# Tanh for the sigmoids and paired logarithms in the scan stage of a mixture-of-experts and Mamba block

## The chip, the core and the metric

The kernel runs on one core of a Trainium2 chip, as one launch. The metric is the time on the device in microseconds (us); before the change it is 2516.98 us, the median of three runs (2516.44 to 2519.33). Engines are called as the profile calls them: PE (matmuls), DVE (VectorE), ACT (ScalarE), POOL (GpSimd), SP (the queue that issues most DMAs).

## What is computed

The input is one sequence of 4096 rows of 256 numbers, all float32. Three layers follow each other:

```
x = x + 0.5 * moe(layernorm(x))          # 8 experts, top 2, and one shared expert
x = x + mamba(layernorm(x))              # the scan stage, below
x = x + 0.5 * moe(layernorm(x))

def mamba(x):
    h = rmsnorm(x, norm1_w)
    z = (h @ in_w) * sigmoid(h @ gate_w)                 # 512 channels
    dt = softplus(z @ dt_w + dt_b)                       # per row and channel
    B, C = split(z @ bc_w)                               # 16 states each
    state[n] = exp(dt * A[n]) * state[n] + (dt * z) * B[n]   # along the rows
    y = sum over n of C[n] * state[n], plus z * Dp
    x = x + y @ out_w
    hn = rmsnorm(x, ffn_norm_w)
    return x + (silu(hn @ fg_w) * (hn @ fu_w)) @ fd_w    # hidden size 704
```

Only the middle layer, the scan stage, is touched by the change.

## The kernel before

The three layers are three phases with a barrier between them: `moe` with the tag a, `mamba` with the tag b (names in the profile begin with b_), `moe` with the tag c. In the trace the scan stage lies from about 618 to 1898 us.

The scan stage cuts the 4096 rows into 8 chunks of 512. A chunk has 64 units: 16 states times 4 blocks of 128 channels. In unit u ACT makes the decay (`decay`, L1182: exp of dt times A, into one of two PSUM banks dA), POOL makes the input (`input_of_scan`, L1053: dtz times the broadcast row of B, into one of four SBUF buffers dB), DVE runs the scan over the 512 rows (L1445), PE turns the states of an earlier unit (L1215) and DVE weighs them by C and adds them to acc (`weigh`, L1457 and L1460). ACT's decay runs one unit ahead of the scan and waits for the scan before the last one, since there are two banks. POOL runs three units ahead and waits for the scan four units before its own.

All other work of a chunk is laid into these 64 slots by the table `AT`, which says in which slot each piece is issued. An engine works through its slots in order. `front` is the work on the next chunk (layer norm, rms norm, the products in and gate, z, B and C, dt and its softplus), `back` that on the chunk before (out product, rms norm, the feed-forward part). Within a slot the orders are: on ACT decay, the kept state, front, back; on POOL input, front, softplus, back; on DVE scan, back, weigh, front. So a DVE operation of front comes behind the slot's weigh, one of back directly behind the slot's scan. Chunk 0's own front has nothing beside it: it is the prologue, about 618 to 679 us. The last chunk's back is the epilogue, about 1838 to 1898 us. In these two, softplus is on DVE (prologue) and there are no scans.

Four pieces are touched by the change:

- **The gate.** For each of the 4 blocks ACT computes the sigmoid as exp(-ln(1 + exp(-x))), three activations (L1111, L1115, L1118) in slots of their own, and DVE multiplies with the in product (L1398, z).
- **The feed-forward part.** For each of 6 blocks (the last has 64 channels): the same three activations on the gate product (L1164, L1171, L1174), a copy of the up product from PSUM to the SBUF tile ff on ACT (L1168), and on DVE ff times the gate product from PSUM (L1432), then ff times the sigmoid eB, both in SBUF (L1436).
- **Softplus of dt.** For each of 4 blocks ACT computes |v|, relu(v), e = exp(-|v|) (L1124, L1125, L1127, slot `dt_exp`), then in slot `dt_log` ln(1 + e) and 1 + e (L1133, L1135). DVE computes the rounding error of 1 + e from eo and ea, both in SBUF (L1403, slot `dt_low`). POOL adds the logarithm to dt (L954), takes the error off (L958) and multiplies by z (L962).
- **The activation tables.** ACT loads one table set at the start of the stage, `natural_log_exp_and_others` (L1077), which has exp and ln. It loads no other until the next phase.

## Time and profile before

| | |
|---|---|
| median of 3 runs | 2516.98 us |
| the profiled execution | 2518.06 us on the device, span 2516.3 us |
| busy in the span | PE 85%, DVE 60%, ACT 45%, POOL 53% |
| scan stage | about 618 to 1898 us |
| of it, chunks of 64 units with the scan | about 679 to 1836 us |

The profile is of one execution. A line of a group view names the line of the code, the engine, the operation, what is written and read, how often it ran, its busy time and mean duration, and the idle time of its engine just before it with what ended it. A line of the timeline gives start and duration in us; consecutive instructions of one kind are put together with their count. Two consecutive instructions of DVE or ACT overlap by some hundredths of a us in the records, so that the distance from one start to the next is a little less than the duration.

### The profile page before, as it was taken

To read this page: it belongs to the slowest core of one execution; us is meant where nothing else is said; L and a number is where in the kernel's file an instruction comes from. 1 tells how busy PE (TensorE), PEld (TensorE's weight loads), DVE (VectorE), ACT (ScalarE), POOL (GpSimd) and SP (SyncE) were. 2 spreads that over 40 slices of the span, in tenths; PEclk is the share of its full clock that TensorE was granted. 3 is DMA by queue.
4 is the path that set the end of the run, shared out by engine and by line. 5 is a ranking of instruction groups with operands and counts; after the bars stand their busy time and mean duration, and the time that the engine had idled before them with its cause. 6 is when DMAs were issued, how large, how long until landed. Compare 5 with 4: busy or idle time off the path is not lost. (4 is left out here: it accounts for less than half of the span.)

```text
span 2516.3 us, 37617 instructions
## 1 busy us (share of the span) xinstructions
PE 2140.0 (85%) x11316; PEld 1587.2 (63%) x11317; DVE 1512.1 (60%) x2254; ACT 1135.9 (45%) x1854; POOL 1337.9 (53%) x1102
## 2 busy tenths in 40 slices
PE   7999999996576787868878787786686999999998
PEld 5558999995243545445454544444354657999997
DVE  4412222222499999998999999999934422222222
ACT  2113444543455574655656465564531113444443
POOL 1174444443268676775867667686501074444443
PEclk9999999998777798998979899998897999999999
DMA  4414232233011101111111111011005413222222
GB/s 167 155 52 142 47 48 48 46 49 71 26 41 40 38 30 43 43 47 35 31 51 30 47 39 47 27 34 48 25 17 167 159 51 96 46 48 48 47 49 36
DMA packets 95582, 145.26 MB, mean 58 GB/s; under 512 B 14657, under 2 KB 70657, under 8 KB 93025
## 3 DMA queue, kind: packets, MB, share of 16 engines
q1 hardware_dynamic: 64032, 106.28, 13.0%
q0 software_dynamic: 31424, 37.53, 9.2%
q8 instruction: 52, 0.85, 0.1%
q14 instruction: 74, 0.60, 0.1%
HBM read 103.12 MB, written 40.65 MB: 57 GB/s over the span
## 5 line engine op out<-in xcount | busy, mean ns | idle before, releaser
L1053 POOL TENSOR_TENSOR b_dB<-b_dtz,b_Bn 128x512 f32<-128x512 f32 x512 | 673.6, 1321 | 321.2 <-DVE b_h L1445 262.4
L1445 DVE TENSOR_TENSOR_SCAN b_h<-b_dA,b_state,b_dB 128x512 f32<-128x512 f32 x512 | 649.3, 1269 | 10.7 <-ACT b_dA L1182 5.2
L1215 PE MATMUL b_pH<-const,b_h 128*128 128x128 f32 x2048 | 356.8, 305 | 272.0 <-DVE b_acc L1460 217.7
L1215 PEld LDWEIGHTS b_pH<-const,b_h 128*128 128x128 f32 x2048 | 258.8, 155 | 455.8 <-issue 199.7
L1182 ACT ACTIVATE b_dA<-b_dt,b_negA 128x512 f32<-128x512 f32 x512 | 352.1, 689 | 430.1 <-DVE b_h L1445 426.1
L1460 DVE SCALAR_TENSOR_TENSOR b_acc<-b_pH,b_C,b_acc 128x512 f32<-128x512 f32 x480 | 349.0, 727 | 23.6 <-PE b_pH L1215 23.4
L339 POOL DMA_INDIRECT x<-a_ys,a_slot_ids x71 | 112.5, 1585 | 150.9 <-DVE a_ys L728 134.4
L339 POOL DMA_INDIRECT out<-c_ys,c_slot_ids x71 | 112.4, 1583 | 150.9 <-DVE c_ys L728 136.4
L390 ACT ACTIVATE c_x_all<-Wc 128x1024 f32 x142 | 149.9, 1057 | 77.0 <-PE c_pU L514 32.9
L390 ACT ACTIVATE a_x_all<-Wa 128x1024 f32 x142 | 149.9, 1057 | 76.9 <-PE a_pU L514 35.3
L523 PE MATMUL a_pY<-Wa,a_hT 128*128 x568 | 134.5, 380 | 0.8 <-DVE a_ys L728 0.8
L523 PE MATMUL c_pY<-Wc,c_hT 128*128 x568 | 134.5, 380 | 0.8 <-DVE c_ys L728 0.8
L1252 PE MATMUL b_pF<-b_z,w_dt_w 128*128 128x512 f32 x256 | 122.5, 606 | 0.4 <-DVE b_C L1406 0.4
L523 PEld LDWEIGHTS a_pY<-Wa,a_hT 128*128 128x128 f32 x568 | 102.4, 190 | 12.2 <-issue 1.2
L523 PEld LDWEIGHTS c_pY<-Wc,c_hT 128*128 128x128 f32 x568 | 102.4, 190 | 12.2 <-issue 1.2
L331 POOL DMA_INDIRECT c_xs<-normed_c,c_slot_ids x71 | 69.4, 978 | 73.0 <-PE c_pC L501 71.1
L331 POOL DMA_INDIRECT a_xs<-normed_a,a_slot_ids x71 | 69.4, 978 | 73.0 <-PE a_pC L501 71.1
L1316 PE MATMUL b_pK<-b_fd_w,b_ff 128*128 128x256 f32 x320 | 88.5, 414 | 2.6 <-DVE b_ff L1436 2.6
L1306 PE MATMUL b_pK<-b_hnT,b_fg_w 128*128 128x512 f32 (+1 forms) x180 | 90.0, 625 | 0.8 <-ACT b_hnT L1157 0.8
L711 DVE TENSOR_TENSOR a_hT<-a_sg,a_pU 128x512 f32<-128x512 f32 x36 | 24.7, 687 | 109.0 <-PE a_pU L514 109.0
L711 DVE TENSOR_TENSOR c_hT<-c_sg,c_pU 128x512 f32<-128x512 f32 x36 | 24.7, 687 | 109.0 <-PE c_pU L514 109.0
L711 DVE TENSOR_TENSOR a_hT<-a_sg,a_pV 128x512 f32<-128x512 f32 x35 | 24.0, 687 | 103.2 <-PE a_pV L514 103.2
(282 smaller groups left out, 4011.0 us busy)
## 6 DMA issues: line engine op xcount, KB each, us to landing
b_Bn<-b_rows SPq DMA_DIRECT2D x128, 256.0 KB, 3.3
Wa<-moe SPq DMA_DIRECT2D x8, 1536.0 KB, 7.4
Wc<-moe SPq DMA_DIRECT2D x8, 1536.0 KB, 6.9
...
```

The source lines that it names most:

```text
L331: nc.gpsimd.indirect_dma_start(out=xs[:, i % 2, :], out_offset=None, in_=normed, in_offset=bass.IndirectOffsetOnAxis(ap=slot_ids[:, i:i + ...
L339: nc.gpsimd.indirect_dma_start(out=dst, out_offset=bass.IndirectOffsetOnAxis(ap=slot_ids[:, i:i + 1], axis=0), in_=ys[:, i % 2, :], in_off ...
L390: nc.scalar.activation(staged[:, q, half * UP:(half + 1) * UP], Wf[:, bass.ds(e * EXPERT + half * UP, UP)], ACT.Copy).then_inc(R["staged"], 1)
L523: last = nc.tensor.matmul(pY[:, 0:D], hT[:, q, k * P:(k + 1) * P], expert(e, 2 * UP + k * D, D), start=(k == 0), stop=(k == HC - 1))
L1053: g.tensor_tensor(dB[:, u % B_BUFS, :], dtz[:, q, k, :], Bn[:, n % 2, :], ALU.mult).then_inc(s_dB, 1)
L1182: a.activation(dA[u % A_BANKS][:, :], dt[:, q, k, :], ACT.Exp, scale=negA[:, k * N + n:k * N + n + 1]).then_inc(s_dA, 1)
L1215: last = t_.transpose(bank[:, i * P:(i + 1) * P], part, ident)
L1252: last = t_.matmul(pF[DT_BANK[b]][:, :], w["dt_w"][:, d, b * P:(b + 1) * P], z[:, q, d, :], start=(d == 0), stop=(d == EB - 1))
L1306: last = t_.matmul(back_bank(bank, b, alone)[0:m, :], w[name][:, d, b * P:b * P + m], hnT[:, d, :], start=(d == 0), stop=(d == DC - 1))
L1316: last = t_.matmul(pK[t // 2][:, (t % 2) * D:(t % 2 + 1) * D], ff[0:m, b, t * P:(t + 1) * P], rhs, start=(b == 0), stop=(b == FB - 1))
L1445: v_.tensor_tensor_scan(h[:, n % H_BUFS, k, :], dA[u % A_BANKS][:, :], dB[:, u % B_BUFS, :], initial=state[:, n, k:k + 1], op0=ALU.mult, o ...
L1460: v_.scalar_tensor_tensor(acc[:, t, :], pH[v % HT_BANKS][:, :], C_n, acc[:, t, :], op0=ALU.mult, op1=ALU.add).then_inc(s_acc, 1)
```

## The change

- The sigmoid is replaced by a tanh: x * sigmoid(x) = h * (1 + tanh(h)) with h = x/2. The two norm weights are halved once at the start (`half1`, `half2`), so that the gate and the in product come out halved: one activation (tanh) and, on DVE, (tanh + 1) times the halved product, a SCALAR_TENSOR_TENSOR in place of a TENSOR_TENSOR. For z, (1 + tanh(g/2)) * (in/2) is in * sigmoid(g).
- In the feed-forward part ACT has one activation per block (tanh) in place of four. DVE computes (tanh + 1) times the gate product (one input in PSUM), then multiplies by the up product, which it reads from PSUM. Since both products are halved, what is added at the end is doubled in x2.
- The table set at the start is `exp_and_others`, which has exp and tanh but not ln. The logarithms are issued two blocks at a time, in slots 48 and 57, and the compiler puts a table load before each pair and another before the next exp. ea and eo have two buffers each, el is gone, the logarithm is written over ea.
- Of softplus, 1 + e is computed right behind exp in the slot `dt_exp`; the error (`dt_low`) moves to slots 41, 46, 52, 56; POOL first takes the error off (`dt_less`), later adds the logarithm.

```
 AT = {
-    "gate_exp": (18, 22, 26, 31), "gate_ln": (19, 23, 27, 32), "gate_sigmoid": (20, 24, 28, 33),
+    "gate_tanh": (18, 22, 26, 31),
...
-    "dt": (35, 37, 40, 42, 45, 48, 50, 53), "dt_exp": (39, 44, 50, 55), "dt_log": (40, 46, 51, 56),
-    "dt_ln": (42, 47, 53, 58), "dt_low": (42, 47, 53, 58), "dt_sum": (43, 48, 54, 60), "dtz": (44, 49, 55, 60),
+    "dt": (35, 37, 40, 42, 45, 48, 50, 53), "dt_exp": (39, 44, 50, 55), "dt_low": (41, 46, 52, 56), "dt_less": (42, 47, 53, 57),
+    "dt_log": (48, 57), "dt_sum": (49, 50, 58, 59), "dtz": (50, 51, 59, 60),
...
         def softplus(eng, g, u, c, q):
...
-                if u == AT["dt_ln"][b]:
+                if u == AT["dt_less"][b]:
+                    eng.wait_ge(s_relu, n)
+                    eng.wait_ge(s_gain, n)
+                    g.tensor_tensor(dt[:, q, b, :], dt[:, q, b, :], eo[:, b % 2, :], ALU.subtract).then_inc(s_less, 1)
+                if u == AT["dt_sum"][b]:
+                    eng.wait_ge(s_less, n)
                     eng.wait_ge(s_el, n)
-                    g.tensor_tensor(dt[:, q, b, :], dt[:, q, b, :], el[:, :], ALU.add).then_inc(s_log, 1)
-                if u == AT["dt_sum"][b]:
-                    eng.wait_ge(s_log, n)
-                    eng.wait_ge(s_gain, n)
-                    g.tensor_tensor(dt[:, q, b, :], dt[:, q, b, :], eo[:, :], ALU.subtract).then_inc(s_dt, 1)
+                    g.tensor_tensor(dt[:, q, b, :], dt[:, q, b, :], ea[:, b % 2, :], ALU.add).then_inc(s_dt, 1)
...
-            act.preload_act_table_set("natural_log_exp_and_others")
+            act.preload_act_table_set("exp_and_others")
...
+            a.activation(half1[:, :], w["norm1"][:, :], ACT.Copy, scale=0.5).then_inc(s_neg, 1)
+            a.activation(half2[:, :], w["norm2"][:, :], ACT.Copy, scale=0.5).then_inc(s_neg, 1)
...
-                        a.activation(eF[:, :], front_bank(1, b, alone)[:, :], ACT.Exp, scale=-1.0).then_inc(s_eF, 1)
+                        a.activation(eF[:, :], front_bank(1, b, alone)[:, :], ACT.Tanh).then_inc(s_gate, 1)
-
-                    if u == AT["gate_ln"][b]:
-                        act.wait_ge(s_eF, n + 1)
-                        a.activation(eF[:, :], eF[:, :], ACT.Ln, bias=1.0).then_inc(s_lnF, 1)
-                    if u == AT["gate_sigmoid"][b]:
-                        act.wait_ge(s_lnF, n + 1)
-                        a.activation(eF[:, :], eF[:, :], ACT.Exp, scale=-1.0).then_inc(s_sigF, 1)
...
-                        wait(act, s_gain, n)
-                        a.activation(ea[:, :], pF[bank][:, :], ACT.Abs, bias=w["dt_b"][:, b:b + 1]).then_inc(s_ea0, 1)
+                        wait(act, s_dt, n - 1)
+                        a.activation(ea[:, b % 2, :], pF[bank][:, :], ACT.Abs, bias=w["dt_b"][:, b:b + 1]).then_inc(s_ea0, 1)
...
+                for i in range(2):
+                    if u == AT["dt_log"][i]:
+
+                        for b in (2 * i, 2 * i + 1):
+                            act.wait_ge(s_gain, c * EB + b + 1)
+                            a.activation(ea[:, b % 2, :], ea[:, b % 2, :], ACT.Ln, bias=1.0).then_inc(s_el, 1)
...
-                        v_.tensor_tensor(z[:, q, b, :], eF[:, :], front_bank(0, b, alone)[:, :], ALU.mult).then_inc(s_z, 1)
+                        v_.scalar_tensor_tensor(z[:, q, b, :], eF[:, :], 1.0, front_bank(0, b, alone)[:, :],
+                                                op0=ALU.add, op1=ALU.mult).then_inc(s_z, 1)
...
-                        v_.tensor_tensor(ff[0:m, b, :], ff[0:m, b, :], back_bank(0, b, alone)[0:m, :], ALU.mult).then_inc(s_gu, 1)
+                        v_.scalar_tensor_tensor(ff[0:m, b, :], eB[0:m, :], 1.0, back_bank(0, b, alone)[0:m, :],
+                                                op0=ALU.add, op1=ALU.mult).then_inc(s_gu, 1)
...
-                        v_.tensor_tensor(ff[0:m, b, :], ff[0:m, b, :], eB[0:m, :], ALU.mult).then_inc(s_ff, 1)
+                        v_.tensor_tensor(ff[0:m, b, :], ff[0:m, b, :], back_bank(1, b, alone)[0:m, :], ALU.mult).then_inc(s_ff, 1)
```

The change moves instructions on three engines. First DVE, from slot 41 of the pass over chunk 1, before; b_h is a scan, b_acc a weigh, b_eo the error of 1 + e, b_ff the feed-forward products:

```order
L1445 SCALAR_TENSOR_TENSOR b_h<-b_dA,b_state,b_dB 128x512
L1460 SCALAR_TENSOR_TENSOR b_acc<-b_pH,b_C,b_acc 128x512
L1445 SCALAR_TENSOR_TENSOR b_h<-b_dA,b_state,b_dB 128x512
L1460 SCALAR_TENSOR_TENSOR b_acc<-b_pH,b_C,b_acc 128x512
L1403 SCALAR_TENSOR_TENSOR b_eo<-b_eo,b_ea 128x512
L1445 SCALAR_TENSOR_TENSOR b_h<-b_dA,b_state,b_dB 128x512
L1432 TENSOR_TENSOR b_ff<-b_ff,b_pK 128x512
```

The same place on DVE with the change (the scan is now L1430, the weigh L1445, the error L1385):

```order
L1430 SCALAR_TENSOR_TENSOR b_h<-b_dA,b_state,b_dB 128x512
L1445 SCALAR_TENSOR_TENSOR b_acc<-b_pH,b_C,b_acc 128x512
L1385 SCALAR_TENSOR_TENSOR b_eo<-b_eo,b_ea 128x512
L1430 SCALAR_TENSOR_TENSOR b_h<-b_dA,b_state,b_dB 128x512
L1416 SCALAR_TENSOR_TENSOR b_ff<-b_eB,b_pK 128x512
L1445 SCALAR_TENSOR_TENSOR b_acc<-b_pH,b_C,b_acc 128x512
L1430 SCALAR_TENSOR_TENSOR b_h<-b_dA,b_state,b_dB 128x512
L1421 TENSOR_TENSOR b_ff<-b_ff,b_pK 128x512
```

The error has moved one slot up, to slot 41, still behind the weigh of its slot; the two feed-forward products of block 2 have come a slot earlier too, and each reads one input from PSUM.

POOL, softplus of blocks 0 and 1 between the inputs b_dB (one per slot), before:

```order
L954 TENSOR_TENSOR b_dt<-b_dt,b_el 128x512
L1053 TENSOR_TENSOR b_dB<-b_dtz,b_Bn 128x512
L958 TENSOR_TENSOR b_dt<-b_dt,b_eo 128x512
L1053 TENSOR_TENSOR b_dB<-b_dtz,b_Bn 128x512
L962 TENSOR_TENSOR b_dtz<-b_dt,b_z 128x512
L1053 TENSOR_TENSOR b_dB<-b_dtz,b_Bn 128x512 x3
```

POOL at the same place with the change:

```order
L952 TENSOR_TENSOR b_dt<-b_dt,b_eo 128x512
L1051 TENSOR_TENSOR b_dB<-b_dtz,b_Bn 128x512 x5
L952 TENSOR_TENSOR b_dt<-b_dt,b_eo 128x512
L1051 TENSOR_TENSOR b_dB<-b_dtz,b_Bn 128x512 x2
L956 TENSOR_TENSOR b_dt<-b_dt,b_ea 128x512
L1051 TENSOR_TENSOR b_dB<-b_dtz,b_Bn 128x512
L960 TENSOR_TENSOR b_dtz<-b_dt,b_z 128x512
L956 TENSOR_TENSOR b_dt<-b_dt,b_ea 128x512
L1051 TENSOR_TENSOR b_dB<-b_dtz,b_Bn 128x512
L960 TENSOR_TENSOR b_dtz<-b_dt,b_z 128x512
```

Three operations per block, spread over three slots, have become one in slot 42 (and 47) that needs the error, and four in slots 49 to 51 that need the logarithms.

ACT around the first pair of logarithms (slots 47 to 50) with the change; b_dA is a decay, b_ea<-b_ea directly behind a load a logarithm:

```order
L1165 ACTIVATE b_dA<-b_dt,b_negA 128x512 x2
L1171 ACTIVATE b_state<-b_h 128x4
L1128 ACT_TABLE_LOAD
L1128 ACTIVATE b_ea<-b_ea 128x512 x2
L1165 ACT_TABLE_LOAD
L1165 ACTIVATE b_dA<-b_dt,b_negA 128x512 x2
L1117 ACTIVATE b_ea<-b_pF,w_dt_b 128x512
L1118 ACTIVATE b_dt<-b_pF,w_dt_b 128x512
L1120 ACTIVATE b_ea<-b_ea 128x512
L1122 ACTIVATE b_eo<-b_ea 128x512
```

Before, no load stands here; the logarithm (L1133) and 1 + e (L1135) of one block come behind a decay, and the block's exp (L1127) up to two slots before them.

## Rows read from the trace of the kernel before

**Rows 1.** Chunks with scans: length; PE, PEld, DVE, ACT, POOL busy; clock, DMA.
```profile
696.00:1832.00 1136.00, 875.70 (x3662) 536.24 (x3661) 1098.93 (x1332) 631.03 (x1214) 803.33 (x619) 0.89 0.13 38
```
**Rows 2.** Groups of instructions on DVE, 600 to 1900 us.
```profile
L1445 DVE TENSOR_TENSOR_SCAN b_h<-b_dA,b_state,b_dB 128x512 f32<-128x512 f32 x512 | 649.3, 1269 | 10.7 <-ACT b_dA L1182 5.2 <-POOL b_dB L1053 3.6 <-DVE b_stats L1375 1.4
...
L1403 DVE SCALAR_TENSOR_TENSOR b_eo<-b_eo,b_ea 128x512 f32<-128x512 f32 x32 | 27.9, 871 | 6.2 <-ACT b_eo L1135 6.2
```
**Rows 3.** Waits of DVE, 690 to 1830 us: total us, times, longest.
```profile
DVE b_acc L1460 <- PE b_pH L1215: 20.1, 26, 2.5
DVE b_z L1398 <- ACT b_eF L1118: 5.0, 7, 0.8
```
**Rows 4.** Timeline, DVE: start us, us, what.
```profile
1278.00 0.71 DVE L1412 SCALAR_TENSOR_TENSOR b_z<-b_z,w_Dp,b_pF 128x512 f32<-128x512 f32 x1
1278.64 0.74 DVE L1457 TENSOR_SCALAR b_acc<-b_pH,b_C 128x512 f32<-128x512 f32 x1
...
1334.19 0.66 DVE L1432 TENSOR_TENSOR b_ff<-b_ff,b_pK 128x512 f32<-128x512 f32 x1
1334.77 0.74 DVE L1460 SCALAR_TENSOR_TENSOR b_acc<-b_pH,b_C,b_acc 128x512 f32<-128x512 f32 x1
```
**Rows 5.** Timeline, DVE and POOL, slots 40 and 42.
```profile
1349.55 0.72 DVE L1460 SCALAR_TENSOR_TENSOR b_acc<-b_pH,b_C,b_acc 128x512 f32<-128x512 f32 x1
1349.71 1.28 POOL L1053 TENSOR_TENSOR b_dB<-b_dtz,b_Bn 128x512 f32<-128x512 f32 x1 [0.93 <-DVE b_h L1445]
...
1352.77 1.28 POOL L954 TENSOR_TENSOR b_dt<-b_dt,b_el 128x512 f32<-128x512 f32 x1
...
1353.86 0.74 DVE L1403 SCALAR_TENSOR_TENSOR b_eo<-b_eo,b_ea 128x512 f32<-128x512 f32 x1
```
**Rows 6.** Timeline, POOL and DVE, slots 53 and 58.
```profile
1228.07 1.28 POOL L1053 TENSOR_TENSOR b_dB<-b_dtz,b_Bn 128x512 f32<-128x512 f32 x1
1228.53 1.37 DVE L1403 SCALAR_TENSOR_TENSOR b_eo<-b_eo,b_ea 128x512 f32<-128x512 f32 x1
...
1231.01 0.84 DVE L1436 TENSOR_TENSOR b_ff<-b_ff,b_eB 128x512 f32<-128x512 f32 x1
...
1239.91 2.26 POOL L1053 TENSOR_TENSOR b_dB<-b_dtz,b_Bn 128x512 f32<-128x512 f32 x1
...
1240.37 0.67 DVE L1403 SCALAR_TENSOR_TENSOR b_eo<-b_eo,b_ea 128x512 f32<-128x512 f32 x1
```
**Rows 7.** Timeline, DVE and POOL: the normalised rows, prologue and slot 3.
```profile
626.05 1.38 DVE L1368 TENSOR_SCALAR b_hrow<-b_xf,b_mv,b_rstd 128x256 f32<-128x256 f32 x4 [1.54 <-POOL b_rstd L1030]
...
1262.83 1.27 POOL L1053 TENSOR_TENSOR b_dB<-b_dtz,b_Bn 128x512 f32<-128x512 f32 x1 [0.56 <-DVE b_h L1445]
1263.31 1.90 DVE L1368 TENSOR_SCALAR b_hrow<-b_xf,b_mv,b_rstd 128x256 f32<-128x256 f32 x4
```
**Rows 8.** Timeline, ACT, first phase: a table load between two activations.
```profile
33.22 0.60 ACT L373 ACTIVATE Wa<-a_pC 128x512 f32<-128x512 f32 x1 [6.99 <-PE a_pC L467]
33.83 1.28 ACT L369 ACT_TABLE_LOAD   x1
35.12 0.60 ACT L369 ACTIVATE a_sg<-a_pG 128x512 f32<-128x512 f32 x1
```
**Rows 9.** Timeline, ACT, slot 46.
```profile
1360.69 0.69 ACT L1182 ACTIVATE b_dA<-b_dt,b_negA 128x512 f32<-128x512 f32 x1 [1.74 <-DVE b_h L1445]
1361.32 0.61 ACT L1133 ACTIVATE b_el<-b_ea 128x512 f32<-128x512 f32 x1
```
**Rows 10.** Timeline, prologue: third block's softplus, first decays, first scan.
```profile
667.78 0.69 ACT L1124 ACTIVATE b_ea<-b_pF,w_dt_b 128x512 f32<-128x512 f32 x1 [0.82 <-DVE b_eo L1403]
...
678.83 1.28 DVE L1445 TENSOR_TENSOR_SCAN b_h<-b_dA,b_state,b_dB 128x512 f32<-128x512 f32 x1 [1.52 <-POOL b_dB L1053]
```
**Rows 11.** Timeline, PE, epilogue: last up product, first down product.
```profile
1877.50 1.88 PE L1306 MATMUL b_pH<-b_hnT,b_fu_w 128*64 128x512 f32 x4
...
1881.96 0.48 PE L1316 MATMUL b_pK<-b_fd_w,b_ff 128*128 128x256 f32 x1 [2.58 <-DVE b_ff L1436]
```

More of the change, by code:

```diff
@@ L766 @@
     "hnT": 27, "ffn_gate_product": (29, 34, 39, 44, 49, 54), "ffn_up_product": (29, 36, 41, 46, 51, 56),
-    "ffn_exp": (31, 36, 41, 46, 51, 56), "ffn_up_copy": (32, 37, 42, 47, 52, 57), "ffn_ln": (32, 37, 42, 47, 52, 57),
-    "ffn_sigmoid": (33, 38, 43, 48, 53, 58), "ffn_gate": (33, 38, 43, 48, 53, 58),
-    "ffn_product": (34, 39, 44, 49, 54, 59), "down": (60, 61, 62, 63, 64, 65, 66, 67), "x2": (65, 69),
+    "ffn_tanh": (31, 36, 41, 46, 51, 56), "ffn_gate": (32, 37, 42, 47, 52, 57),
+    "ffn_product": (33, 38, 43, 48, 53, 58), "down": (60, 61, 62, 63, 64, 65, 66, 67), "x2": (65, 69),
 }
@@ L827, in mamba @@
         eB = sb("eB", [P, CH])
-        ea = sb("ea", [P, CH])
-        eo = sb("eo", [P, CH])
-        el = sb("el", [P, CH])
+        ea = sb("ea", [P, 2, CH])
+        eo = sb("eo", [P, 2, CH])
         state = sb("state", [P, N, EB])
@@ L841, in mamba @@
         nhalf = sb("nhalf", [P, CT])
+        half1 = sb("half1", [P, DC])
+        half2 = sb("half2", [P, DC])
         dA = [pb(f"dA{i}") for i in range(A_BANKS)]
@@ L893, in mamba @@
         s_el = sem("el")
-        s_log = sem("log")
+        s_less = sem("less")
         s_gain = sem("gain")
@@ L905, in mamba @@
         s_hnT = sem("hnT")
-        s_eB = sem("eB")
-        s_lnB = sem("lnB")
-        s_sigB = sem("sigB")
-        s_up = sem("up")
+        s_tanh = sem("tanh")
         s_gu = sem("gu")
@@ L1103, in front @@
                         wait(act, s_fullF[0], c * F_USES[0])
[L1104 removed]
+                        a.activation(hT[:, d, :], pF[d][:, :], ACT.Copy, scale=half1[:, d:d + 1]).then_inc(s_hT, 1)
                 for b in range(EB):
                     n = c * EB + b
[L1107 removed]
+                    if u == AT["gate_tanh"][b]:
                         act.wait_ge(s_fullF[1], c * F_USES[1] + 2 + b)
                         wait(act, s_z, n)
[L1111 to L1118 removed]
+                        a.activation(eF[:, :], front_bank(1, b, alone)[:, :], ACT.Tanh).then_inc(s_gate, 1)
                     if u == AT["dt_exp"][b]:
@@ L1155, in back @@
                         act.wait_ge(s_fullK[d], c * K_USES + 2)
-                        a.activation(hnT[:, d, :], pK[d][:, :], ACT.Copy, scale=w["norm2"][:, d:d + 1]).then_inc(s_hnT, 1)
+                        a.activation(hnT[:, d, :], pK[d][:, :], ACT.Copy, scale=half2[:, d:d + 1]).then_inc(s_hnT, 1)
                 for b in range(FB):
                     m = P if b < FB - 1 else F_LAST
-                    if u == AT["ffn_exp"][b]:
+                    if u == AT["ffn_tanh"][b]:
                         act.wait_ge(s_fullK[0], c * K_USES + 3 + b)
-                        wait(act, s_ff, c * FB + b)
-                        a.activation(eB[0:m, :], back_bank(0, b, alone)[0:m, :], ACT.Exp, scale=-1.0).then_inc(s_eB, 1)
-                    if u == AT["ffn_up_copy"][b]:
-                        act.wait_ge(s_fullK[1], c * K_USES + 3 + b)
-                        a.activation(ff[0:m, b, :], back_bank(1, b, alone)[0:m, :], ACT.Copy).then_inc(s_up, 1)
-                    if u == AT["ffn_ln"][b]:
-                        act.wait_ge(s_eB, c * FB + b + 1)
-                        a.activation(eB[0:m, :], eB[0:m, :], ACT.Ln, bias=1.0).then_inc(s_lnB, 1)
-                    if u == AT["ffn_sigmoid"][b]:
-                        act.wait_ge(s_lnB, c * FB + b + 1)
-                        a.activation(eB[0:m, :], eB[0:m, :], ACT.Exp, scale=-1.0).then_inc(s_sigB, 1)
+                        wait(act, s_gu, c * FB + b)
+                        a.activation(eB[0:m, :], back_bank(0, b, alone)[0:m, :], ACT.Tanh).then_inc(s_tanh, 1)
             def decay(u, c, q):
@@ L1232, in front @@
                             pe.wait_ge(s_hT, DC * (c + 1))
-                            wait(pe, (s_z, s_eF)[bank], c * EB + b - (1 if alone and b else 0))
+                            wait(pe, (s_z, s_gate)[bank], c * EB + b - (1 if alone and b else 0))
                             for d in range(DC):
@@ L1301, in back @@
                             used = c * FB + b - (1 if alone and b else 0)
-                            wait(pe, (s_gu, s_up)[bank], used)
-                            if bank == 0:
-                                wait(pe, s_eB, used)
+                            wait(pe, (s_gu, s_ff)[bank], used)
                             for d in range(DC):
@@ L1420, in back @@
                         dve.wait_ge(s_fullK[i], c * K_USES + 3 + FB)
-                        v_.tensor_tensor(xb[:, 2 * i:2 * i + 2, :], xb[:, 2 * i:2 * i + 2, :],
-                                         pK[i][:, :].rearrange("p (t d) -> p t d", t=2), ALU.add).then_inc(s_x2, 1)
+                        v_.scalar_tensor_tensor(xb[:, 2 * i:2 * i + 2, :], pK[i][:, :].rearrange("p (t d) -> p t d", t=2), 2.0,
+                                                xb[:, 2 * i:2 * i + 2, :], op0=ALU.mult, op1=ALU.add).then_inc(s_x2, 1)
                 if u == AT["back_mean"]:
```

28 lines of the change are left out of this document (10 added, 18 removed).

## The prediction

> **What bounds the kernel now.** I read the slices first, then the busy time per stretch, the groups by line, the waits, and last the timeline slot by slot. Only the scan stage changes. In its chunks DVE is busy 1098.93 of 1136 us, 97%, ACT 56% and POOL 71% [rows 1]. So DVE sets the time there: whatever is put on it, or makes it stand, is paid in full, and what is taken off ACT pays only where DVE waits for ACT. Such waits are small: 5.0 us for the last step of the sigmoid, seven times about 0.7, once per chunk; 20.1 us more are waits for PE's transposes, which the change leaves alone [rows 3]. A scan takes 1.27, a weigh 0.73; the records overlap by some 0.08, so a unit with nothing else lasts about 1.84 us. In the prologue and the epilogue there are no scans, and chains of single operations set the time [rows 10, 11].
>
> Within the 1.27 that DVE shows for a scan, 0.67 to 0.74 is what its other operations of 128x512 take, unless POOL is at work. That exception decides this case.
>
> **Term 1: where the error of 1 + e lands (L1403, now L1385).** It is the DVE operation of softplus with both inputs in SBUF. In the prologue, beside an idle POOL, it takes 0.69, four times; over all 32 the mean is 871 ns [rows 2], so the 28 in the chunks take 27.9 - 2.8 = 25.1 us. The timeline shows why they differ. In slot 53 POOL had begun an operation 0.46 before it; DVE's took 1.37, that is, it stood until POOL's was over [rows 6]. In slots 42 and 47 it took 0.74: POOL's addition of the logarithm had begun 1.09 before and was about to end [rows 5]. Slots 42 and 47 are cheap only because that addition (dt_ln) sits in POOL's same slot and delays the next input dB.
>
> With the change the error sits in slots 41 and 46, where POOL has nothing but dB. dB starts when the scan of the slot is over, 0.16 after the weigh starts (slot 40 shows it: 1349.55 and 1349.71) [rows 5]; the error starts 0.64 after the weigh, so 0.48 into dB. Such a place exists today: the four normalised rows of slot 3 come behind the weigh, 0.48 after dB began, and take 1.90 in place of 1.38 alone, every time in the six chunks like this one [rows 7]. In slot 56 it is the same. In slot 52 POOL is still working off the four operations of slots 49 to 51: I get dB running since about 0.4 when the error comes. So I expect all 28 at about 1.30: between 0.67 + 0.52 = 1.19 (from the normalised rows) and 1.37 (slot 53), nearer to the latter because it is the same instruction. 28 x 1.30 = 36.4, less 25.1: **+11.3 us** (8.2 to 13.3). The other bound is from slot 58, where POOL had also begun 0.46 before, but DVE's took 0.67 and POOL's 2.26 instead of 1.27 [rows 6]: if DVE won like that everywhere, 28 x 0.67 = 18.8, **-6.3 us**. Of the 14 instructions in slots 53 and 58 of seven chunks I could not find what tells the winner; but the place without a POOL operation before dB, slot 3, always lost.
>
> The Trainium skill, SBUF — State Buffer, section "Who interferes with whom", says that a VectorE instruction with two SBUF inputs and a GpSimd instruction that reads SBUF exclude each other for the whole instruction, and that the one issued first keeps the other out. By that rule all 28 lose and the sum is the one above; slot 58 (DVE 0.67, POOL 2.26, POOL's record the earlier one) is not what it says, so the other bound stays.
>
> **Term 2: the feed-forward product.** L1436 had two SBUF inputs, ff times the sigmoid; it now reads one from PSUM, at 0.66 like L1432 [rows 4]. Six of the old ones took 0.84 behind a POOL operation [rows 6]: 6 x 0.18 = **-1.1**. The work itself is not less: two DVE operations per block before and after.
>
> **Term 3: TENSOR_TENSOR to SCALAR_TENSOR_TENSOR.** By starts, the former costs 0.58 (1334.19 to 1334.77), the latter with one PSUM input 0.64 (1278.00 to 1278.64) [rows 4]. z 28, first product 42, x2 14 in the chunks: 84 x 0.06 = **+5.0**.
>
> **Term 4: the wait for the sigmoid of block 3.** With one tanh in slot 31 it is ready when DVE comes in slot 32. The in product that z also needs ends 0.4 before DVE would come, so I take the whole away: **-5.0** [rows 3]. Bounds 0 and -5.0.
>
> **Term 5: the table loads in the chunks.** 4 per pass, 7 passes. A load takes 1.28, follows the activation before it and is followed by the next at once [rows 8]. For the first pair, count from the start of scan 47. ACT: scan over 1.27, decay of 49 from 1.4 to 2.0, kept state 0.1, load 1.28, two logarithms at 0.61, load 1.28, decay of 50 0.69 [rows 8, 9]: ready at 6.6. DVE: three scans (1.19 each by starts), two feed-forward products (0.64, 0.58), three weighs (0.65): scan 50 may start at 6.7. So the loads just fit. Behind the late decay stand ACT's four activations for dt of block 2 (slot 50), which DVE needs in slot 52 only. The second pair (slot 57) has 1.6 to spare, since the error of slot 56 and two products lengthen the slots. In chunk 0 there is no back work and three slots are 5.5: a wait of about 1.0, once: **+1.0**. Taken at nothing otherwise, hidden by DVE's 2.2 us per slot; bounds 0 and +4 (0.5 per pass).
>
> The Trainium skill, ScalarE: Activation LUTs, section "What ACT_TABLE_LOAD costs", has 1283 ns for the load, as here, and adds about 1380 ns of drain per switch. Between 33.82 and 35.12 there is no room for it [rows 8]; by that figure term 5 would be about 27 us, an estimate from the page, and is not in the sum.
>
> **POOL's crowd.** Four operations of 1.27 and three dB in slots 49 to 51 put POOL some 3 us behind; it is three units ahead with four buffers, about 5.5 us, so no scan waits. At the chunk's end dtz of block 3 is done about 2 us before scan 0 of the next chunk needs its dB. 0.
>
> **Term 6: the prologue.** Nothing covers it. Block 1's 1 + e is ready at 666.2; load and two logarithms to 668.6; block 2's first activation waits for block 0's sum on DVE, until 668.9 in place of 667.78 [rows 10]. Then a load before exp, block 3's four activations (675.0), load and two logarithms (677.4), four DVE operations of which the last ends 679.7, and dB: scan at 681.1 in place of 678.83, less 0.2 for the earlier z: **+2.1** (1 to 4).
>
> **Term 7: the epilogue.** The down products start when the last ff is there, 1881.96. PE's last up product ends at 1877.50 + 1.88 = 1879.38 [rows 11]; with tanh and the first product done by then, one product of 0.7 leads to 1880.15: **-1.8**. Earlier blocks are paced by PE.
>
> **Sum:** 11.3 - 1.1 + 5.0 - 5.0 + 1.0 + 2.1 - 1.8 = +11.5. The profiled execution took 2518.06 with a span of 2516.3; the median is 2516.98. I add the sum to the median: **2528.5 us**, 0.5% slower.
>
> **Rivals.**
> - *DVE wins the port.* At the new places DVE gets in before POOL, as in slot 58. For it: seven cases. Against: slot 3, and slot 53 at the same offset. Term 1 is -6.3 and the sum -6.1: 2510.9, faster. If only three of four places go that way, and slot 52 stays at 1.37, term 1 is -1.4 and the result 2515.8, no change. Together 0.22: 0.11 and 0.11.
> - *The loads don't fit.* Term 5 stands at the edge. If a switch costs 1.3 more than rows 8 show (say, because what is behind it starts cold), the first pair makes DVE wait 2.5 in six chunks and 3.6 in one, the second 1.0 in seven: +25 on top of the sum, 2553. The first us is free only up to 0.1. Against it: rows 8. 0.06. The page's drain would do just this.
> - *POOL is off beat.* After the changes before it, dB is late or early enough that about half of the 28 miss it, and term 1 is about +3: 2520, at the edge of slower. 0.12, half of it counted as no change.
> - *ACT's relief pays.* ACT sheds some 60 us, and PE's waits (20.1) shrink with it because ACT also feeds PE. Then 2505 to 2512. Against it: ACT's idle time ends by waits for the scan, and the transposes wait for PE's own long products. 0.04.
>
> **How the numbers follow.** Forecast 0.56 (slower), DVE wins 0.22, loads 0.06, half missed 0.12, relief 0.04. 0.2% (5 us) is about what a measurement here can tell from no change. Slower by more: 0.56 + 0.06 + 0.06 = 0.68; within: 0.11 + 0.06 = 0.17; faster by more: 0.11 + 0.04 = 0.15. Range: the likeliest case alone is 2522 to 2535; down to 2511 it takes in most of the rivals on the other side; 2553 is left out.
>
> **What would show it.** L1385 (error of 1 + e) with a mean near 1.3 us in place of 0.87, each with a POOL dB begun 0.4 to 0.5 before: term 1. No wait of z for the tanh: term 4. L1416 at 0.72, L1421 at 0.66 and never 0.84: terms 2, 3. Waits of the scan for dA right behind the logarithms, once in chunk 0, about 1 us: term 5; if they are there in each chunk at 2 us, the second rival. First scan about 2 us later after the prologue, down products 1.8 us earlier after the last up product. I am wrong if L1385 stays at 0.7 to 0.9.

## The result, and the profile after

The changed kernel took 2537.81 us (median of 4 runs, 2535.31 to 2543.83), the kernel before 2516.71 beside it (4 runs, 2515.04 to 2519.33). The recorded ratio is 1.0073, 95% interval 1.0057 to 1.009 (the medians alone give 1.0084, inside it): slower, by some 18 us. The profiled execution took 2536.67 with a span of 2534.9; before it was 2516.3, so 18.6 us are to be found in the trace.

The stages, by the starts of DVE's instructions in both traces:

| stretch | before, us | after, us | difference |
|---|---|---|---|
| first phase, to the first statistics | 622.49 | 625.01 | +2.5 |
| statistics to C's copy | 37.43 | 38.87 | +1.4 |
| C's copy to the first scan | 18.91 | 21.86 | +2.95 |
| first to last scan | 1144.44 | 1157.37 | +12.9 |
| last scan to the last x2 | 70.72 | 68.70 | -2.0 |
| last x2 to the third phase | 9.42 | 8.67 | -0.75 |
| third phase | 612.89 | 614.42 | +1.5 |

The first and third phases run the same code; their 4.0 us are the difference between two executions, not the change (in the profiled executions of the twelve experiments the first statistics start at 622.0 to 623.7, and the third phase lasts 612.4 to 614.8).

The chunks with scans, same columns as [rows 1]: ACT has lost 52 us of work, and DVE is as full as before, with fewer instructions done in the same stretch (1320 for 1332).

```profile
696.00:1832.00 1136.00, 868.21 (x3592) 533.79 (x3592) 1101.83 (x1320) 578.86 (x1067) 776.60 (x619) 0.88 0.13 39
```

DVE's groups in the chunks, 690 to 1850 us, of after; they answer to [rows 2, 4]. The error of 1 + e takes 1373 ns where it took 25.1 / 28 = 897, and z and the feed-forward products are at 0.66 to 0.67.

```profile
L1385 DVE SCALAR_TENSOR_TENSOR b_eo<-b_eo,b_ea 128x512 f32<-128x512 f32 x28 | 38.4, 1373 | 0.0
L1416 DVE SCALAR_TENSOR_TENSOR b_ff<-b_eB,b_pK 128x512 f32<-128x512 f32 (+1 forms) x42 | 27.6, 657 | 0.0
L1421 DVE TENSOR_TENSOR b_ff<-b_ff,b_pK 128x512 f32<-128x512 f32 (+1 forms) x42 | 27.5, 656 | 0.0
...
L1379 DVE SCALAR_TENSOR_TENSOR b_z<-b_eF,b_pF 128x512 f32<-128x512 f32 x28 | 18.8, 671 | 0.0
```

The same groups of before, 690 to 1830 us, for the comparison:

```profile
L1436 DVE TENSOR_TENSOR b_ff<-b_ff,b_eB 128x512 f32<-128x512 f32 (+1 forms) x42 | 28.7, 684 | 0.0
L1432 DVE TENSOR_TENSOR b_ff<-b_ff,b_pK 128x512 f32<-128x512 f32 (+1 forms) x42 | 27.5, 655 | 0.0
L1403 DVE SCALAR_TENSOR_TENSOR b_eo<-b_eo,b_ea 128x512 f32<-128x512 f32 x28 | 25.1, 897 | 0.0
...
L1398 DVE TENSOR_TENSOR b_z<-b_eF,b_pF 128x512 f32<-128x512 f32 x28 | 18.9, 675 | 5.0 <-ACT b_eF L1118 5.0
```

DVE's waits after (total, times, longest), 690 to 1850 us, answering to [rows 3]. The wait of z for the sigmoid is gone, and the decay's longest is 1.0. The waits for PE's transposes have risen; between the first and the last scan they sum to 18.6 before and 22.0 after, and this is how they are counted from here on.

```profile
DVE b_acc L1445 <- PE b_pH L1198: 23.3, 33, 2.5
DVE b_h L1430 <- ACT b_dA L1165: 6.2, 9, 1.0
DVE b_h L1430 <- issue: 2.9, 1, 2.9
```

One error in slot 41 and one in slot 52, timelines of DVE and POOL. In slot 41 dB had begun 0.48 before; the error took 1.34. In slot 52 POOL is behind and dB had begun 0.42 before (the record joins two): 1.40. In 28 places dB had begun 0.27 to 0.50 before, and the durations are 1.32 to 1.56.

```profile
1365.98 1.27 POOL L1051 TENSOR_TENSOR b_dB<-b_dtz,b_Bn 128x512 f32<-128x512 f32 x1 [0.56 <-DVE b_h L1430]
1366.46 1.34 DVE L1385 SCALAR_TENSOR_TENSOR b_eo<-b_eo,b_ea 128x512 f32<-128x512 f32 x1
...
1391.72 2.95 POOL L1051 TENSOR_TENSOR b_dB<-b_dtz,b_Bn 128x512 f32<-128x512 f32 x2
1392.14 1.40 DVE L1385 SCALAR_TENSOR_TENSOR b_eo<-b_eo,b_ea 128x512 f32<-128x512 f32 x1
```

The end of the prologue after, answering to [rows 10]. From block 2 on, everything is one chain through ACT's loads.

```profile
673.23 0.69 ACT L1117 ACTIVATE b_ea<-b_pF,w_dt_b 128x512 f32<-128x512 f32 x1 [0.37 <-DVE b_dt L956]
...
674.51 1.28 ACT L1120 ACT_TABLE_LOAD   x1
675.81 0.63 ACT L1120 ACTIVATE b_ea<-b_ea 128x512 f32<-128x512 f32 x1
...
679.45 1.28 ACT L1128 ACT_TABLE_LOAD   x1
...
685.74 1.28 DVE L1430 TENSOR_TENSOR_SCAN b_h<-b_dA,b_state,b_dB 128x512 f32<-128x512 f32 x1 [1.52 <-POOL b_dB L1051]
```

### The profile page after: what moved, and what is told of

It reads as the page before. It is cut to its first block and busy times, and to the rows that moved or that the text cites. A ratio compares the mean times of both kernels' runs of the same rounds, so it can differ in the third digit from the quotient of the medians.

```text
span 2534.9 us, 37386 instructions
## 1 busy us (share of the span) xinstructions
PE 2152.0 (85%) x11316; PEld 1598.5 (63%) x11317; DVE 1524.9 (60%) x2254; ACT 1072.5 (42%) x1680; POOL 1310.1 (52%) x1102
## 5 line engine op out<-in xcount | busy, mean ns | idle before, releaser
L1051 POOL TENSOR_TENSOR b_dB<-b_dtz,b_Bn 128x512 f32<-128x512 f32 x512 | 652.0, 1278 | 356.0 <-DVE b_h L1430 294.0
L1430 DVE TENSOR_TENSOR_SCAN b_h<-b_dA,b_state,b_dB 128x512 f32<-128x512 f32 x512 | 649.5, 1269 | 12.7 <-ACT b_dA L1165 6.2
L1198 PE MATMUL b_pH<-const,b_h 128*128 128x128 f32 x2048 | 362.2, 309 | 283.1 <-DVE b_acc L1445 228.5
L1445 DVE SCALAR_TENSOR_TENSOR b_acc<-b_pH,b_C,b_acc 128x512 f32<-128x512 f32 x480 | 349.3, 728 | 27.0 <-PE b_pH L1198 26.6
L711 DVE TENSOR_TENSOR a_hT<-a_sg,a_pU 128x512 f32<-128x512 f32 x36 | 24.8, 688 | 110.6 <-PE a_pU L514 110.6
L711 DVE TENSOR_TENSOR c_hT<-c_sg,c_pU 128x512 f32<-128x512 f32 x36 | 24.8, 688 | 109.0 <-PE c_pU L514 109.0
L711 DVE TENSOR_TENSOR c_hT<-c_sg,c_pV 128x512 f32<-128x512 f32 x35 | 24.1, 688 | 103.2 <-PE c_pV L514 103.2
```

Source lines behind the costliest of these rows:

```text
L1051: g.tensor_tensor(dB[:, u % B_BUFS, :], dtz[:, q, k, :], Bn[:, n % 2, :], ALU.mult).then_inc(s_dB, 1)
L1198: last = t_.transpose(bank[:, i * P:(i + 1) * P], part, ident)
L1430: v_.tensor_tensor_scan(h[:, n % H_BUFS, k, :], dA[u % A_BANKS][:, :], dB[:, u % B_BUFS, :], initial=state[:, n, k:k + 1], op0=ALU.mult, o ...
L1445: v_.scalar_tensor_tensor(acc[:, t, :], pH[v % HT_BANKS][:, :], C_n, acc[:, t, :], op0=ALU.mult, op1=ALU.add).then_inc(s_acc, 1)
```

## The experiments

Each was timed beside the kernel before, in 4 to 12 executions. "Loop" is the time from the first to the last scan: 1144.44 before, 1157.37 after. "PE waits" are DVE's waits for the transposes in it: 18.6 before, 22.0 after.

**1. The error directly behind the scan, in the changed kernel.**

```
+            def first(u, c, q):
+                for b in range(EB):
+                    if u == AT["dt_low"][b]:
+                        dve.wait_ge(s_eo, c * EB + b + 1)
+                        v_.scalar_tensor_tensor(eo[:, b % 2, :], eo[:, b % 2, :], 1.0, ea[:, b % 2, :],
+                                                op0=ALU.subtract, op1=ALU.subtract).then_inc(s_gain, 1)
...
+                    if has_front:
+                        first(u, c + 1, 1 - q)
```

The same lines are gone from `front`; `first` is called directly behind the scan, ahead of `back`, and in the prologue ahead of `front`.

> The changed kernel, with the error of 1 + e (L1385) issued directly behind the scan of its slot instead of behind the slot's weigh; slots unchanged. Port theory (VectorE and GpSimd exclude each other on operations that read two SBUF inputs, the later one waits): DVE's operation now starts before POOL's input dB, so its 28 instances in the chunks go from 1.33 us to about 0.67, and the time falls by 28 x 0.66 = 18 us, to about 2519. Rival (the table loads and ACT's order cost the time): no change against the changed kernel, 2537. Third possibility: POOL, now the later one, is delayed so that dB comes late; then the gain is smaller and scans wait for dB.

Measured: 2522.77, ratio 1.0009 (1.0 to 1.0019). Loop 1144.50, 12.9 less than after and no more than before. The group of errors in the chunks:

```profile
L1357 DVE SCALAR_TENSOR_TENSOR b_eo<-b_eo,b_ea 128x512 f32<-128x512 f32 x28 | 23.6, 844 | 0.0
```

A place where slot 46 now has the error before dB. DVE takes 0.66, and it is POOL that stands: its dB takes 1.64 for 1.27.

```profile
1066.28 0.66 DVE L1357 SCALAR_TENSOR_TENSOR b_eo<-b_eo,b_ea 128x512 f32<-128x512 f32 x1
...
1066.43 1.64 POOL L1051 TENSOR_TENSOR b_dB<-b_dtz,b_Bn 128x512 f32<-128x512 f32 x1 [0.56 <-DVE b_h L1432]
```

Slot 52 alone stays long, up to 1.53: there POOL's dtz (L960), one of the four operations of slots 49 to 51, is already running. PE waits were 22.3. So what the errors took beyond 0.66 each is VectorE waiting for POOL's operation to end, and moving one instruction by one place takes nearly the whole loss back.

**2. The same move in the kernel before.** The diff is that of experiment 1, in the code of before.

> The kernel before, with the same single move: the error of 1 + e directly behind the scan of its slot. Port theory: the 28 instances took 25.1 us, now 28 x 0.67 = 18.8, so 6 us less than before, about 2511. Rival (the port plays no part in the kernel before): no change, 2517.

Measured: 2543.83, ratio 1.0098 (1.008 to 1.0115), loop 1164.93. I was wrong, and the trace says how: in the slots of before (42, 47, 53, 58) it is not dB that is in flight behind the scan, but POOL's addition of the logarithm.

```profile
1071.08 1.27 POOL L954 TENSOR_TENSOR b_dt<-b_dt,b_el 128x512 f32<-128x512 f32 x1
1071.52 1.37 DVE L1376 SCALAR_TENSOR_TENSOR b_eo<-b_eo,b_ea 128x512 f32<-128x512 f32 x1
```

Errors took 38.7 us in the chunks, and the product of two SBUF inputs 33.8 for 28.7: in slots 44 and 49 it now meets POOL's dtz in flight and takes 1.16 for 0.66. "Behind the scan" is worth nothing in itself; what counts is what POOL has begun when DVE comes.

**3. The cover taken away in the kernel before.** POOL's logarithm one slot later, DVE's program unchanged.

```
-    "dt_ln": (42, 47, 53, 58),
+    "dt_ln": (43, 48, 54, 59),
```

> The kernel before, DVE and ACT untouched in order; only POOL's addition of the logarithm is one slot later (43, 48, 54, 59), so that it no longer covers the slot of the error (42, 47, 53, 58). Port theory: the error meets a fresh dB each time, 28 x 1.33 = 37.2 in place of 25.1: 12 us slower, about 2529. Rival (what matters is DVE's or ACT's own order): no change, 2517.

Measured: 2535.01, ratio 1.0063 (1.0046 to 1.0079), loop 1156.96, +12.5. Only 5.5 us of it are the errors. In six of the seven passes those of blocks 0 and 1 went from 0.73 to 1.33 (dB 0.49 before) as forecast, but block 2's fell from 1.37 to 0.73 and block 3's is at 0.73 for 0.67 (dB 1.09 before both). 6.2 us more are PE waits, 24.8 for 18.6. From the last scan to the last x2 this execution is 2.5 us longer than the kernel before, at a lower granted clock (0.77 for 0.89 in 30 us of it); experiments 2, 6 and 8 show the same 2.5. So the forecast of 12 us met the loop's +12.5 for half a reason: the rule on who is in flight holds at every place, but dB isn't fresh at every one. The group, and the waits to the end of the stage:

```profile
L1403 DVE SCALAR_TENSOR_TENSOR b_eo<-b_eo,b_ea 128x512 f32<-128x512 f32 x28 | 30.6, 1093 | 0.0
...
DVE b_acc L1460 <- PE b_pH L1215: 28.7, 38, 2.5
```

**4. No table loads in the changed kernel.** The logarithm is replaced by a tanh, so it isn't computed; everything else stands.

```
-    a.activation(ea[:, b % 2, :], ea[:, b % 2, :], ACT.Ln, bias=1.0)
+    a.activation(ea[:, b % 2, :], ea[:, b % 2, :], ACT.Tanh, bias=1.0)
```

> The changed kernel with the logarithm replaced by a tanh of 1 + e, which is in the loaded table set, so that the loads in the scan stage go (dt is then not the softplus). Port theory: only what the loads cost in the prologue (about 3 us) and once in chunk 0 (1 us) comes back: about 2533. Rival (the loads are what made the change slower): nearly all comes back, 2517 to 2520.

Measured: 2531.77, ratio 1.0056 (1.0035 to 1.0077), against 1.0073 of after. The first scan comes 19.22 after C's copy in place of 21.86: the loads are 2.6 us of the prologue. The loop is no shorter (1158.38): the decay's waits fell by the 1.0 of term 5, PE waits rose by 2.3. Errors stay at 1383 ns. The rival that the loads are the cause falls.

**5. The constant as a per-partition value, in the changed kernel.**

```
-    scalar_tensor_tensor(z[...], eF[:, :], 1.0, front_bank(...)...)
+    scalar_tensor_tensor(z[...], eF[:, :], const[:, C_ONES:C_ONES + 1], front_bank(...)...)
...
```

The gate of the feed-forward part has the same edit.

> The changed kernel with one difference: the constant 1.0 of the 70 SCALAR_TENSOR_TENSOR instructions of z and of the gate is read as one value per partition from a column of ones in SBUF, and no longer stands in the instruction. The computation is the same. Theory (the mis-sized term 3: what costs 0.06 us is the per-partition scalar of the rows that I sized it from, and not the third operand): the two groups go from 0.66 and 0.67 us to 0.72 and 0.73 each, about 68 x 0.06 = +4 us in the chunks, ratio to the kernel before 1.009. Rival A (the rows with w_Dp were longer for another reason, their place or what runs beside them): both groups stay at 0.66 and 0.67, ratio 1.0073 as the changed kernel. Rival B: the longer instructions are hidden in VectorE's waits for TensorE, the groups go up and the span stays within 1 us.

Measured: 2543.7, ratio 1.0097 (1.0082 to 1.0112). Both groups went up as the theory has it, 657 to 719 and 671 to 736 ns:

```profile
L1416 DVE SCALAR_TENSOR_TENSOR b_ff<-b_eB,const,b_pK 128x512 f32<-128x512 f32 (+1 forms) x42 | 30.2, 719 | 0.0
...
L1379 DVE SCALAR_TENSOR_TENSOR b_z<-b_eF,const,b_pF 128x512 f32<-128x512 f32 x28 | 20.6, 736 | 0.0
```

By the ratios it costs 6 us against after. The loop of this execution is 8.9 longer: 4.4 are these two groups, and PE waits rose by 4.3. Rivals A and B fall: the groups did not stay, and nothing was hidden. So a value per partition costs what term 3 charged, and a constant doesn't.

**6. Error behind the scan and POOL's logarithm out of its way, in the kernel before.** Experiments 2 and 3 together.

> The kernel before with the error of 1+e directly behind the scan and, in difference to the second experiment, the GpSimd operation of the logarithm (L954) in the slot after it (43, 48, 54, 59), so that none is in flight when VectorE starts the error. Theory (who is in flight first holds the shared port, the place in the slot is nothing in itself): the error is 0.67 us in at least 24 of 32 places, its group about 22 us instead of 27.9 in the kernel before and 41.5 in the second experiment; the time -6 us for it, +0 to +8 for what the later logarithm costs TensorE (third experiment), so ratio 0.998 to 1.003. Rival (an instruction directly behind the scan is long whatever GpSimd does): the group stays at 38 to 42 us, ratio 1.009.

Measured: 2530.08, ratio 1.0043 (1.003 to 1.0057), loop 1153.65. The theory on the port holds: 19.9 us for 28 errors, 38.7 in experiment 2, by nothing but POOL's order. The time missed its range of 0.998 to 1.003, for three reasons. DVE's feed-forward product with two SBUF inputs now stands behind dB in two places of a chunk (slots 44 and 49), 1.3 for 0.66; PE waits were 25.3; and the 2.5 us behind the last scan of experiment 3 are there again.

```profile
L1438 DVE TENSOR_TENSOR b_ff<-b_ff,b_eB 128x512 f32<-128x512 f32 (+1 forms) x42 | 35.5, 846 | 0.0
...
L1376 DVE SCALAR_TENSOR_TENSOR b_eo<-b_eo,b_ea 128x512 f32<-128x512 f32 x28 | 19.9, 709 | 0.0
```

Against the kernel before that is -5.2 for the errors, +6.8 for the product and +6.7 for PE waits. The changed kernel shows no such second stall: each of its products reads one input from PSUM, and they stay at 0.66.

**7. The normalisations spread, in the changed kernel of experiment 1.** They are eight instructions of 128x256 a chunk: four write hrow, four write yln.

```
-    "layernorm": 3, "front_squares": 4, "front_mean": 7, "front_rms": 7, "front_row": 9,
+    "layernorm": (3, 4, 5, 6), "front_squares": 7, "front_mean": 10, "front_rms": 10, "front_row": 12,
-    "residual": 20,
+    "residual": (22, 23, 24, 25),
...
```

They are issued in `first`, one to a slot, behind the scan. The load of the next rows (xf) is issued a little later, too.

> The changed kernel with the error directly behind the scan (first experiment) and, beside it, the two normalisations of a chunk (hrow and yln, four instructions each) issued one to a slot directly behind a scan, slots 3 to 6 and 22 to 25, with the squares, the mean and the norm's row moved up to three slots later. Theory (the port rule holds for them too: back to back, three of four of these meet dB in flight and take 1.4 to 1.9 us; directly behind a scan each takes about 0.6): (0.5 x 6 + 1.3 x 7 groups) = -12 us against the first experiment, ratio to the kernel before 0.996. Rival (they are hidden or what they free is given back by TensorE's later start): within 2 us of the first experiment, ratio 1.000 to 1.001.

Measured: 2518.55, ratio 0.9998 (0.9989 to 1.0007). DVE's part came nearly as forecast: its busy time for yln went from 19.0 to 10.8 and for hrow from 14.6 to 11.8, together -11. But the loop fell by 3.3 only, to 1141.18, since PE waits rose from 22.3 to 29.9, and 2.4 more are waits for ACT's squares. Half of the PE waits lie in one place of a chunk, 2.2 to 2.6 us in six chunks and 0.95 in one: DVE's weigh whose turned states come behind PE's slot 29. PE and its clock just ahead of slot 29 (second row), and in the same chunk around the first of the gate's products, where the clock is full (first row; length, then PE, PEld, DVE, ACT and POOL busy, clock):

```profile
993.00:1003.00 10.00, 10.00 (x49) 7.34 (x49) 8.19 (x10) 3.34 (x7) 5.25 (x6) 1.00 0.03 10
...
1019.00:1024.00 5.00, 3.12 (x10) 2.00 (x11) 5.00 (x7) 2.24 (x5) 3.80 (x3) 0.75 0.23 52
```

```profile
994.13 1.88 PE L1219 MATMUL b_pF<-b_hT,w_gate_w 128*128 128x512 f32 x4
...
1022.44 3.12 PE L1219 MATMUL b_pF<-b_hT,w_gate_w 128*128 128x512 f32 x4
1025.40 1.88 PE L1287 MATMUL b_pK<-b_hnT,b_fg_w 128*128 128x512 f32 x4
1027.11 1.88 PE L1287 MATMUL b_pK<-b_hnT,b_fu_w 128*128 128x512 f32 x4
```

Three products stand in a row ahead of the transposes. In the kernel before, the wait there was 0.9 in five chunks and 2.54 in one, and that one is where the gate's product took 3.12 for 1.88, in a stretch where the granted clock was 0.77, partly at the lower level (1.2 GHz). Here it took 2.99 to 3.27 in five of the six chunks with a long wait (3.12 above, at 0.75); the sixth is the last chunk, which has no gate product. With the normalisations spread the long case became the rule.

**8. The same in the kernel before**, on top of experiment 6.

> The kernel before with the same three moves as the last one: the error behind the scan with the logarithm's GpSimd operation a slot later, and the two normalisations spread one to a slot behind the scans. Theory: the sixth experiment's ratio less 12 us of 2517, that is 0.994 to 0.998, and the group of the normalisations at 0.6 us each. Rival: as with the changed kernel, within 2 us of the sixth experiment.

Measured: 2527.31, ratio 1.0029 (1.0016 to 1.0041): 1.4 thousandths less than experiment 6, where twelve us were forecast. The loop is 1154.04, no less; PE waits rose from 25.3 to 34.9. The same give-back.

**9. PE's row of three taken apart, on top of experiment 1.**

```
-    "gate": (16, 20, 24, 29), "ffn_up_product": (29, 36, 41, 46, 51, 56),
+    "gate": (16, 20, 24, 28), "ffn_up_product": (30, 36, 41, 46, 51, 56),
```

> The first experiment's kernel (changed kernel, error behind the scan) and, beside it, the three products that TensorE has in one slot (29) taken apart: the gate's last one a slot earlier (28), the up product's first one a slot later (30). Theory (what VectorE waits for there, 0.88 to 2.54 us a chunk before the sum over the states, is TensorE's row of three products ahead of the transposes, twice as long for the gate's group, 3.12 for 1.45 to 1.88 us, where the granted clock stands low): the wait in this slot goes in all seven chunks, -6 to -9 us against the first experiment, ratio to the kernel before 0.997 to 0.999. Rival (the wait moves to slot 28 or 30 with its length): within 2 us of the first experiment, ratio 1.000 to 1.002.

Measured: 2518.11, ratio 0.9984 (0.9973 to 0.9995). The wait in that place (0.9 in six chunks, 2.4 in one) is gone in six and 0.7 in the last, -7.2 together; but in this execution the waits in slots 16 and 63 rose by 4.7, so that PE waits fell by 3.3 only, to 19.0, and the loop by 4.9, to 1139.56. The ratio lies in the theory's range, the loop falls short of its 6 us.

**10. The same on top of experiment 7.**

> The seventh experiment's kernel (error behind the scan, normalisations spread) with the same two products moved as in the last one. There the wait in slot 29's place was 2.2 to 2.6 us in six chunks and 0.94 in one, 15.8 us together, and took back most of what the spread normalisations gave. Theory: 10 to 15 us less than the seventh experiment, ratio 0.994 to 0.996. Rival (what VectorE gains is given back at the next place where TensorE is behind): within 3 us of the seventh experiment, ratio 0.999.

Measured: 2503.87, ratio 0.9931 (0.9914 to 0.9948), a little more than forecast; the loop fell by 15.4, to 1125.76, and PE waits by 15.0, to 14.9. DVE's waits to the end of the stage, experiments 7 and 10:

```profile
DVE b_acc L1447 <- PE b_pH L1198: 35.0, 37, 2.6
```
```profile
DVE b_acc L1447 <- PE b_pH L1198: 19.5, 29, 1.4
```

In the chunk shown above PE's products now come one to a slot, each at 1.88, with the transposes between them:

```profile
1021.59 1.88 PE L1219 MATMUL b_pF<-b_hT,w_gate_w 128*128 128x512 f32 x4
1023.31 0.60 PE L1198 MATMUL b_pH<-const,b_h 128*128 128x128 f32 x4
1023.75 1.88 PE L1287 MATMUL b_pK<-b_hnT,b_fg_w 128*128 128x512 f32 x4
1025.47 0.60 PE L1198 MATMUL b_pH<-const,b_h 128*128 128x128 f32 x4
1025.90 1.88 PE L1287 MATMUL b_pK<-b_hnT,b_fu_w 128*128 128x512 f32 x4
```

**11. The turn of hrow a slot earlier, on top of experiment 10** (`front_row` 11, `front_turn` and `hT` 13).

> The last one's kernel with the turn of hrow and the norm's row a slot earlier (13 and 11), out of the slot of the first output product. Theory: the waits of 0.2 to 0.5 us in slots 13 and 14 of a chunk go, the one of 1.36 before the second output product stays, -2 to -4 us against the last one. Rival: nothing moves, within 1 us, since the four output products and the gate's first one keep TensorE busy from slot 14 to 18 without a pause anyway.

Measured: 2499.29, ratio 0.9913 (0.9894 to 0.9933), loop 1122.59, -3.2; PE waits 10.9. The small waits are gone as forecast, and that of 1.36 is 0.6 to 1.4 (on DVE they lie two slots behind PE's). It is the fastest version, 22 us under the kernel before.

**12. The moves of 7, 9 and 11 in the kernel before**, its error and its POOL order left where they were.

> The kernel before, its sigmoids, its error of 1+e and its logarithm where they were, with the moves of the last experiment alone: the two normalisations spread behind the scans, the gate's last and the up product's first product apart, hrow's turn a slot earlier. Theory (these moves and the change are independent of each other, and the change with its error behind the scan is worth nothing against the kernel before, first experiment: 1.0009): the same step as from the first experiment to the eleventh, 1.0009 to 0.9913, ratio 0.989 to 0.992. Rival (ScalarE's chain of exp, ln, exp for the gate, which ends later than one tanh, is late for the earlier slots, and the sigmoids as one tanh pay only now): ratio 0.994 to 0.998.

Measured: 2509.88, ratio 0.9961 (0.9947 to 0.9975), loop 1134.95. The rival's size is right: once these moves are made, the change together with its error behind the scan is worth some 12 us. The parts, against experiment 11: in the chunks the wait of z for the sigmoid 7.4, errors 27.6 for 23.6, the product with two SBUF inputs 29.0 for 27.6; behind the last scan 1.6; against that stands the prologue, 2.9 longer with the change. The rival's reason, the chain of the sigmoid, holds for 7.4, of which 5.0 were there in the kernel before. PE waits are alike (11.5 and 10.9). Part of the loop's difference may be that this execution's records are longer throughout (the scan 1275 ns for 1269).

```profile
L1405 DVE SCALAR_TENSOR_TENSOR b_eo<-b_eo,b_ea 128x512 f32<-128x512 f32 x28 | 27.6, 985 | 0.0
...
DVE b_z L1400 <- ACT b_eF L1118: 7.4, 7, 1.2
```

## Why the prediction was right, and where it was not

It said 2528.5, range 2511 to 2536, slower at 0.68. By the ratio the changed kernel stands at 2535 on the median shown before, 1 us inside the range and 7 us above the value; its own median, 2537.81, is 1.8 above the range's end. Direction and main cause were right. That the size came so near is in part luck: 5.0 us of term 3 that weren't there stood in for costs that I had left out or sized too low. Without them I would have said 2523.5.

- **Term 1, the error of 1 + e: +11.3 forecast, +13.3 measured** (38.4 less 25.1). Right in place, mechanism and size: a mean of 1.37, just above my nearest row. Shown from both sides: by experiment 1 (error before dB, loop -12.9), and in the kernel before by experiments 2 and 6 (long with POOL's logarithm in flight, short without). The other bound, DVE wins the port, did not occur once in 28. I counted its cases wrong, too: slot 58 has six, not seven. In the pass over chunk 0 the error there takes 1.17 beside the addition of the logarithm, and the one of slot 47 takes 1.19, not 0.74.
- **Term 2, two SBUF inputs gone: -1.1 forecast, -1.1 measured** (28.7 to 27.6).
- **Term 3, the other form of instruction: +5.0 forecast, 0 measured.** This is the step that failed. The 0.64 between starts that I took came from z times w_Dp [rows 4], which reads its scalar from SBUF, one for each partition; the new instructions have a constant in them. L1416 takes 657 beside 655 of the TENSOR_TENSOR, z 671 beside 675, x2 663 beside 661. Experiment 5 gave exactly the missing difference back (+62 and +65 ns). The row was near in name and differed in an operand.
- **Term 4, the wait for the sigmoid: -5.0 forecast, -5.0 measured.**
- **Term 5, loads in the chunks: +1.0 forecast, +1.0 measured** (the scan's waits for the decay went from 5.2 to 6.2; the one more is 1.04, in slot 50 of chunk 0, as I had it). The 28 loads in the chunks take 1283 ns each, and ACT's slack covers them. The drain that the Trainium skill adds (ScalarE: Activation LUTs, "What ACT_TABLE_LOAD costs") is in no row: at 674.51 a load takes 1.28 and exp starts at 675.81. In experiment 4 all loads together were worth some 4 us by the ratios, whose intervals overlap.
- **Term 6, the prologue: +2.1 forecast, +2.95 measured** behind C's copy, within its bounds. My chain ended at +20.98 after C's copy; block 2's first activation came 0.4 later than I had it, the rest is tenths at each step of ACT and DVE. Another +1.4 lies ahead of C's copy and was not in the sum: PE had the lower clock level for longer there (rows below).
- **Term 7, the epilogue: -1.8 forecast, -2.0 measured.**
- **Left out: PE.** I wrote that the change leaves the waits for the transposes alone. They rose by 3.4 after, by 6.2 in experiment 3 and by 7.6 from experiment 1 to 7, where only POOL's or DVE's order had moved. There is one profile of each kernel, so how much of the 3.4 belongs to the change isn't shown. In the loop 13.3 + 3.4 - 5.0 + 1.0 + 0.8 (other waits of scans, for dB and issue) - 1.1 = 12.4 of 12.9 are found; 0.5 is open.

The 15 us that begin 15 us behind the first statistics, before and after (length, PE busy first, clock the third from the end). The difference in clock is worth 0.11 x 15 = 1.7 us of PE's work at full clock, an estimate from these two rows:

```profile
637.50:652.50 15.00, 13.99 (x32) 5.94 (x31) 2.75 (x4) 7.43 (x12) 0.00 (x0) 0.96 0.00 0
```
```profile
640.00:655.00 15.00, 15.00 (x31) 6.29 (x29) 2.07 (x3) 2.39 (x4) 0.00 (x0) 0.85 0.00 1
```

From the statistics to C's copy the variants of the changed kernel took 37.3 to 38.9, those of the kernel before 37.4 to 38.8, so I don't put this down to the change.

So the sum was 7.1 low against the profiled 18.6. Term 3 was 5.0 too high. Too low were PE's waits by 3.4, term 1 by 2.0, small waits and the open rest by 1.3, and the prologue by 0.9; the epilogue and what follows it gave 0.9 more than I had. That leaves 5.4 in the untouched phases and ahead of C's copy, which I take for the difference of two executions. It isn't fully shown: the ratio's interval is 14 to 23 us, and without the 5.4 the difference would be 13.2.

Why PE's clock is lower in one case than in another at the same place wasn't settled: I can show that the pause of PE before it lies differently (experiments 7 and 10), not what sets the level. Open too is slot 58 of before [rows 6], where the record of dB begins 0.46 ahead of the error and yet dB stands. Experiment 3 removes it. Experiment 12, whose POOL order and place of the error are those of before, has it in two passes; in four others the error of slot 58 takes 1.15 to 1.37. So there it isn't the place in the slot that decides.
